# A two-layer attention tower on one core: projections as three 16-bit products, splits on GpSimd, and a fixed table of slots

### What is the reference?

```python
h = emb[tokens] + pe                                    # 16 x 512 x 256
x = layernorm(h)                                        # stage one: T=16, B=512, 16 heads of 16
q, k, v = dora(x, q), x @ k_w.T + k_b, dora(x, v)       # dora: W = m / |V + B A| * (V + B A)
attn = softmax(q k^T / sqrt(16)) over the 16 entries of axis 0
h = h + (attn v) @ out_w.T + out_b
x = layernorm(h)                                        # stage two: B=16, S=512, 16 heads of 16
idx, gates = top_2(relu(mean_s(x) @ gw1.T + gb1) @ gw2.T + gb2), softmax
svd(x, p) = x @ Wm_p.T + sum_k gates_k U_k (S_k * (V_k x)) + b_p
q, k, v = svd(x, q) / sqrt(16), svd(x, k), svd(x, v)
h = h + svd(softmax(q k^T) v, o)                        # attention over 512 tokens of a sequence
```

### What was edited?

- The inputs of the q, k, v and output projections and their weights are each held as a high and a low 16-bit part, and each product becomes three (high x high, high x low, low x high). The pooling sums become two 16-bit products. The transposes of tokens and context take both parts, so they are twice as many, of 16-bit numbers.
- The low and high parts are made by GpSimd (context, weights of stage two), or by ScalarE (high) and GpSimd (low) for the normalised rows of stage one. Stage two's input rows lie in DRAM as the two parts.
- The split of the maxima moves from VectorE to GpSimd (three operations for two), from one buffer to two, and the DMA of their rows moves from ScalarE's queue to SyncE's.
- Main weights and biases of all four projections are scaled ahead by powers of two, with more sums of squares in setup and gating; the exponential and the output rows are scaled back.
- The order worked out by rules is replaced by a table for each engine and stage, giving each token its block.

```diff
--- before.py
+++ after.py
@@ -37,6 +37,7 @@
 FAR = 2.0 ** 15
 TOP, MOST = 2.0 ** 13, 2.0 ** 10
 
+PRODUCTS = ((0, 0), (0, 1), (1, 0))
 PARTS = dict(q=(0, 0, 1), k=(0, 1, 0))
 NPROB = 8
 
@@ -56,6 +57,49 @@
 def place(j):
 
     return j % 2 * 2 + j // 2
+
+
+BANKS = dict(x="T", m="T", q0="A", k0="B", ct1="A", o0="B", o1="A", wo="B", q1="A", k1="B", ct0="B", v0="A", v1="B", t0="A", t1="B", wq="A", wk="B", wv="A", pl="B")
+FIRST = dict(
+    PE="""0:m/0/1 1:pv/-1/3.0,x/-1/3 2:q1_/1/0,q1/1/0 3:ct1/-1/0,o0_/-1/0,o0/-1/0,o1_/-1/0,o1/-1/0 4:m/0/2 5:pv/0/0.0 6:x/0/0
+    7:k1_/1/0,k1/1/0 8:m/0/3 9:pv/0/1.0 10:x/0/1 11:v0_/1/0,v0/1/0,v1_/1/0,v1/1/0 12:m/1/0 13:pv/0/2.0,x/0/2
+    14:ct0/0/0,t0/2/0,t1/2/0 15:q0_/2/0,q0/2/0,k0_/2/0,k0/2/0,pl/-1/0""",
+    DVE="""0:m/0/1 1:x/-1/3 2:pns/2/0,q1/1/0 3:o0/-1/0,o1/-1/0 4:m/0/2 6:lns/-1/0,x/0/0 7:k1/1/0 8:m/0/3 9:pna/2/0 10:x/0/1
+    11:v0/1/0,v1/1/0 12:m/1/0 13:lna/-1/0,x/0/2 15:q0/2/0,k0/2/0,pl/-1/0""",
+    ACT="""1:pv/-1/3.0 2:q1/1/0 3:ct1/-1/0 5:pv/0/0.0 7:k1/1/0 9:pv/0/1.0 10:xs/2/0 13:pv/0/2.0 14:hs/-1/0,ct0/0/0,t0/2/0,t1/2/0
+    15:q0/2/0,k0/2/0""",
+    POOL="""2:cs/-1/3,vc/0/3 3:mh/0/2 6:nm/0/0 7:mh/0/3,cs/0/0 10:xs/2/0,cs/0/1 11:mh/1/0,rb/0/0 13:cs/0/2 14:hs/-1/0,pg/3/0
+    15:mh/1/1,pa/3/0,vc/1/0,vc/1/1,vc/1/2""",
+    SP="""1:sr/0/3,md/0/1,sw/1/0 3:ps/2/0,st/-1/0 5:sr/1/0,md/0/2 7:prep/3/0 9:sr/1/1,md/0/3 10:sw/1/1 11:rs/0/0 13:sr/1/2,md/1/0
+    15:s2/-1/0""",
+)
+SECOND = dict(
+    PE="""1:pv/-1/3.3,m/0/1 5:pv/0/0.0 7:x/-1/3 9:pv/0/0.1 11:q0_/1/0 13:pv/0/0.2,q0/1/0 15:k0_/1/0,k0/1/0 17:pv/0/0.3,m/0/2
+    21:pv/0/1.0,ct1/-1/0,x/0/0 23:o0_/-1/0 25:pv/0/1.1,o0/-1/0 27:o1_/-1/0,o1/-1/0 29:pv/0/1.2,wo_/0/0,wo/0/0
+    31:wv_/1/0,wv/1/0 33:pv/0/1.3,m/0/3 37:pv/0/2.0 39:x/0/1 41:pv/0/2.1 43:q1_/1/0 45:pv/0/2.2,q1/1/0 47:k1_/1/0,k1/1/0
+    49:pv/0/2.3,m/1/0 51:wq_/2/0 53:pv/0/3.0,wq/2/0,x/0/2 55:wk_/2/0 57:pv/0/3.1,wk/2/0,ct0/0/0 59:v0_/1/0
+    61:pv/0/3.2,v0/1/0,v1_/1/0 63:v1/1/0,t0/2/0,t1/2/0""",
+    DVE="""1:m/0/1 7:x/-1/3 13:q0/1/0 15:k0/1/0 17:m/0/2 21:x/0/0 25:o0/-1/0 27:o1/-1/0 29:wo/0/0 31:wv/1/0 33:m/0/3 39:x/0/1
+    45:q1/1/0 47:k1/1/0 49:m/1/0 53:wq/2/0,x/0/2 57:wk/2/0 61:v0/1/0 63:v1/1/0""",
+    ACT="""1:pv/-1/3.3 5:pv/0/0.0 9:pv/0/0.1 13:pv/0/0.2,q0/1/0 15:k0/1/0 17:pv/0/0.3 21:pv/0/1.0,ct1/-1/0 25:pv/0/1.1 29:pv/0/1.2
+    33:pv/0/1.3 37:pv/0/2.0 41:pv/0/2.1 45:pv/0/2.2,q1/1/0 47:k1/1/0 49:pv/0/2.3 53:pv/0/3.0 57:pv/0/3.1,ct0/0/0
+    61:pv/0/3.2 63:t0/2/0,t1/2/0""",
+    POOL="""9:cs/-1/3,vc/0/3 15:mh/0/2,uo/0/0,uv/1/0 23:cs/0/0 31:mh/0/3,wso/0/0,wsv/1/0 41:cs/0/1 47:mh/1/0,uq/2/0,uk/2/0,rb/0/0
+    55:cs/0/2 57:wsq/2/0 59:wsk/2/0 63:mh/1/1,vc/1/0,vc/1/1,vc/1/2""",
+    SP="""3:sr/0/3,md/0/1 5:prep/2/0 15:sw/1/0 19:sr/1/0,md/0/2 31:st/-1/0 35:sr/1/1 37:md/0/3,rs/0/0 47:sw/1/1 49:sr/1/2
+    51:md/1/0""",
+)
+
+
+def rows(table):
+
+    out = []
+    for line in table.split():
+        block, _, names = line.partition(":")
+        for name in names.split(","):
+            kind, ahead, x = name.split("/")
+            out.append((int(block), kind, int(ahead), tuple(map(int, x.split("."))) if "." in x else int(x)))
...
-            if not self.second:
-                out += [("lns", n - 1, 0)] + self.roots(n) + [("lna", n - 1, 0), ("pl", n - 1, 0)]
-            return in_two(out) + [("st", n - 1, 0), ("s2", n - 1, 0)]
+            return self.epilogue()
         out = []
-        for g in range(GROUPS):
-            ahead = lambda d: (n + (g + d) // 4, (g + d) % 4)
-            before = (n, g - 1) if g else (n - 1, 3)
-            started = [tok for tok in [("sr", *ahead(3)), ("md", *ahead(1))] if have(tok[1])]
-            more, late = self.second_work(n, g) if self.second else self.first_work(n, g)
-            turned = [("x", *before)] if have(before[0]) else []
-            first = 1 if self.second or g in (0, 3) else 2
-            items = in_two(started + more[:first] + turned + more[first:])
-            done = 0
-            for k in range(self.blocks):
-                out.append(("s", n, (g, k)))
...
-                    out += items[done:upto]
-                    done = upto
-            out += late
+        work = [row for row in self.work[engine] if have(n + row[2]) and (row[1], n + row[2], row[3]) not in self.before]
+        for block in range(GROUPS * self.blocks):
+            g, k = divmod(block, self.blocks)
+            dm, ahead = divmod(g + 2, GROUPS)
+            out.append(("s", n, (g, k)))
+            if have(n + dm):
+                out.append(("Ms", n + dm, (ahead, k)))
+            out += [(kind, n + of, x) for at, kind, of, x in work if at == block]
         return out
 
...
+    xh = sb("xh", [P, NT, 2 * D], F16)
+    hnT = sb("hnT", [P, KC, 2, TOK], F16)
     ctxS = sb("ctxS", [P, TOK], F32)
     ctxn = sb("ctxn", [P, NT, D], F32)
-    ctxT = sb("ctxT", [P, KC, TOK], F32)
+    ctxh = sb("ctxh", [P, NT, 2 * D], F16)
+    ctxT = sb("ctxT", [P, KC, 2, TOK], F16)
     res = sb("res", [P, NT, D], F32)
     hout = sb("hout", [P, NT, D], F32)
     hnew = sb("hnew", [P, NT, D], F32)
+    hnewh = sb("hnewh", [P, NT, 2 * D], F16)
...
+                dve.wait_ge(s_parts, 4)
 
             @block.scalar
             def _(act):
                 act.wait_ge(s_w, setup.loads)
-                nc.scalar.activation(spare[:, 0:KC], bias_col["a", "q"][:], ACT.Square, accum_out=ssum[:, 2:3]).then_inc(s_square, 1)
...
-                        pe.wait_ge(free["T"], value(use("x", 2 * c + 1)))
-                        to = bank[ph.bank_of[f"ct{c}"]]
-                        for i in range(NT):
-                            last = nc.tensor.transpose(to[:, i * P:(i + 1) * P], ctxn[:, i, c * P:(c + 1) * P], ident[:])
+                        pe.wait_ge(s["ctx_split"], value(lambda m: slot(m, 2 * c + 1) + 1))
+                        to = bank[ph.bank_of[f"ct{c}"]][:].bitcast(F16)
+                        for part_no in range(2):
+                            for i in range(NT):
+                                last = nc.tensor.transpose(to[:, part_no * TOK + i * P:part_no * TOK + (i + 1) * P],
+                                                           ctxh[:, i, part_no * D + c * P:part_no * D + (c + 1) * P], identh[:])
                         last.then_inc(ready[ph.bank_of[f"ct{c}"]], 1)
...
-                                read_out(value, kind, "t0", "t1", *(["w" + a] if second else []))
-                        last = mm(bank[ph.bank_of[kind]][:], W[a][:, kc, c * P:(c + 1) * P], hnT[:, kc, :], start=(kc == 0), stop=(kc == KC - 1))
+                                read_out(value, kind, "t0", "t1")
+                                if second:
+                                    pe.wait_ge(s["w_split"], value(lambda m: split_count(m, a)))
+                        for i, (of_w, of_x) in enumerate(PRODUCTS):
+                            last = mm(bank[ph.bank_of[kind]][:], Wh[a][:, kc, of_w, c * P:(c + 1) * P], hnT[:, kc, of_x, :],
+                                      start=(kc == 0 and i == 0), stop=(kc == KC - 1 and i == 2))
                         if kc == KC - 1:
                             last.then_inc(ready[ph.bank_of[kind]], 1)
                     return f
...
+                            if half == 0 and second:
+                                pe.wait_ge(s["w_split"], value(lambda m: split_count(m, a)))
                             if kind == "o0":
-                                read_out(value, kind, "ct0", "ct1", *(["wo"] if second else []))
+                                read_out(value, kind, "ct0", "ct1")
                         i = 2 * half + piece
                         for kc in range(KC):
-                            last = mm(bank[ph.bank_of[kind]][:, piece * D:(piece + 1) * D], src[:, kc, i * P:(i + 1) * P], W[a][:, kc, :],
-                                      start=(kc == 0), stop=(kc == KC - 1))
+                            for no, (of_w, of_x) in enumerate(PRODUCTS):
+                                last = mm(bank[ph.bank_of[kind]][:, piece * D:(piece + 1) * D], src[:, kc, of_x, i * P:(i + 1) * P],
+                                          Wh[a][:, kc, of_w, :], start=(kc == 0 and no == 0), stop=(kc == KC - 1 and no == 2))
                         if piece:
                             last.then_inc(ready[ph.bank_of[kind]], 1)
                     return f
...
-                    pe.wait_ge(s["hnew_ready"], value(lambda m: m + 1))
+                    pe.wait_ge(s["hnew_split"], value(lambda m: m + 1))
                     for i in range(NT):
-                        last = mm(bank[ph.bank_of["pl"]][0:BATCH, 0:D], mean_sel[:], hnew[:, i, :], start=(i == 0), stop=(i == NT - 1))
+                        for part_no in range(2):
...
                     def f(m, value, _):
                         wait_bank(act, value, kind)
                         if kind == "ct0" and (not isinstance(m, int) or m > 0):
                             act.wait_ge(ready[ph.bank_of["o1"]], value(lambda m: ph.use["o1", m - 1, 0]))
```

(142 more changed lines are left out.)

181 lines of the change are left out of this document (87 added, 94 removed).

### What did one profiled run look like?

One profiled execution on the slowest core, in us unless ns is written; L12 is line 12 of the kernel. 1 busy time (PEld: TensorE's weight loads), 2 busy tenths in 40 slices (PEclk: granted clock), 3 DMA queues, 4 the chain that ended last, 5 costly groups with the idle time before them and its releaser, 6 DMA issues.

```text
span 1929.2 us, 38480 instructions
## 1 busy us (share of the span) xinstructions
PE 1671.9 (87%) x11671; PEld 769.5 (40%) x11671; DVE 1325.3 (69%) x2737; ACT 1039.2 (54%) x1692; POOL 380.5 (20%) x796
## 2 busy tenths in 40 slices
PE   1478888888888873689999999999999999999997
PEld 0245555555555542223333333333333333333332
DVE  3267776677767753577777777777777777777771
ACT  0144444444444441057666666666666666666674
POOL 3242333232333111101111101111111110111100
PEclk9788989898998986789999999999999999999997
DMA  4344645455455321212212222122222222212211
GB/s 117 106 152 151 187 137 161 153 162 168 141 158 159 124 93 35 87 45 68 71 62 69 74 79 74 44 79 74 64 69 64 68 74 78 74 45 80 64 34 33
DMA packets 173743, 182.27 MB, mean 94 GB/s; under 512 B 21184, under 2 KB 165480, under 8 KB 173680
## 3 DMA queue, kind: packets, MB, share of 16 engines
q1 hardware_dynamic: 169072, 172.02, 28.7%
q0 software_dynamic: 3072, 8.39, 1.6%
q10 hardware_dynamic: 1536, 1.05, 0.2%
HBM read 96.20 MB, written 83.89 MB: 93 GB/s over the span
## 4 chain that ended last, share of the span: by engine, by line
PE 40%; DVE 11%; issue 5%; ACT 3%; DMA 1%; DVEq 0%; SPq 0%; ACTq 0%
PE ctxp L579 10%; DVE mf L744 8%; PE sc L514 7%; PE mx L524 5%; PE bankA L631 3%; PE bankB L646 3%; PE bankA L646 3%; PE bankB L631 2%; ACT prob L685 2%; PE bankT L598 1%; DVE mrow L763 1%; PE bankA L657 1%; PE bankB L657 1%; ACT part_k L700 1%; PE bankA L620 1%
## 5 line engine op out<-in xcount | busy, mean ns | idle before, releaser
L685 ACT ACTIVATE prob<-sc,expscale_f 128x512 f32<-128x512 f32 x1024 | 647.4, 687 | 293.5 <-PE sc L514 285.9
L744 DVE TENSOR_REDUCE mf<-mx 128x1 f32<-128x512 f32 x1024 | 645.7, 679 | 46.1 <-PE mx L524 44.1
L524 PE MATMUL mx<-kstack,qstack 56*128 56x512 f16 x1024 | 364.5, 392 | 15.5 <-DVE mf L744 11.8
L514 PE MATMUL sc<-qstack,kstack 58*128 58x512 f16 x1024 | 341.1, 390 | 24.6 <-ACT prob L685 17.7
L685 ACT ACTIVATE prob<-sc,expscale_a 128x512 f32<-128x512 f32 x256 | 171.3, 687 | 224.0 <-PE sc L516 189.2
L579 PE MATMUL ctxp<-prob,vp 128*32 128x512 f32 x2048 | 280.4, 620 | 0.5 <-ACT prob L685 0.5
L746 DVE TENSOR_REDUCE mf<-mx 128x4 f32<-128x512 f32 x256 | 170.4, 676 | 20.1 <-PE mx L526 19.6
L514 PEld LDWEIGHTS sc<-qstack,kstack 58*128 58x128 f16 x1024 | 77.8, 94 | 260.6 <-ACT prob L685 148.4
L863 POOL COPY vp<-vs 128x64 f32<-128x64 f32 x512 | 93.2, 235 | 434.1 <-DVE vs L789 345.9
L869 POOL TENSOR_TENSOR res<-res,bias_fo 128x1024 f32<-128x1024 f32 x16 | 37.7, 2353 | 567.4 <-DMA res<-h_rows 567.4
L631 PE MATMUL bankA<-hnT,w_q 128*128 128x512 f32 x256 | 141.5, 648 | 2.8 <-ACT hnT L714 2.0
(11 more groups left out here) (206 smaller groups left out, 2067.5 us busy)
## 6 DMA issues: line engine op xcount, KB each, us to landing
kstack<-k_stack SPq DMA_DIRECT2D x256, 96.0 KB, 2.3
qstack<-q_stack SPq DMA_DIRECT2D x256, 96.0 KB, 2.3
q_stack<-part_q SPq DMA_DIRECT2D x64, 256.0 KB, 2.2
k_stack<-part_k SPq DMA_DIRECT2D x64, 256.0 KB, 2.4
res<-h_rows SPq DMA_DIRECT2D x32, 512.0 KB, 3.7
pe_t<-in_c_pe SPq DMA_DIRECT2D x16, 512.0 KB, 4.1
h_rows<-emb_t SPq DMA_DIRECT2D x16, 512.0 KB, 2.7
q_stack<-part_q SPq DMA_DIRECT2D x64, 128.0 KB, 2.1
```

The source lines that it names most:

```text
L514: return mm(to[:], kstack[rows, g, jj, t * P:(t + 1) * P], qstack[rows, g, jj, :], start=True, stop=True)
L524: return mm(to[:], qstack[rows, g, jj, t * P:(t + 1) * P], kstack[rows, g, jj, :], start=True, stop=True)
L685: nc.scalar.activation(prob[:, at, :], sc[k % 2][:], ACT.Exp, scale=expscale[fam][:, 0:1]).then_inc(s["exp_done"], 1)
L744: ins = nc.vector.tensor_reduce(mf[:, t, j:j + 1], mx[k % 2][:], AX.X, ALU.max, negate=True)
```

### What were the times without the change?

| | |
|---|---|
| time, median of 3 | 1942.13 us (1938.26 to 1945.59) |
| the profiled execution's own time | 1931.14 us |
| its span, first to last instruction | 1929.2 us |
| mean granted TensorE clock | 0.939 of full speed |
| TensorE matmul busy | 1671.9 us (87%) |
| VectorE busy | 1325.3 us (69%) |
| ScalarE busy | 1039.2 us (54%) |
| GpSimd busy | 380.5 us (20%) |

### What happened to the run time?

The kernel now needs 4.5% more time.

The changed kernel takes 2026.97 us (median of 4, 2023.71 to 2030.37), the kernel before 1940.2 us beside it: a ratio of 1.0447, with a 95% interval of 1.0411 to 1.0483. It is slower by 4.5%.

The account below looks back on a forecast made before the run. The prediction took TensorE to set the pace in steady state, nearly all on the path in stage two and partly in stage one. 1942 - 50 (stage two) - 45 (stage one) + 8 (setup, gating) = 1855 us, range 1790 to 1920 us.

Parts of the forecast that it names:

- half of stage one's saving kept: Stage one: of 89 us shorter TensorE work about half, 45 us, shortens the kernel, given dependency waits and added GpSimd work.
- GpSimd's two passes: Stage one: GpSimd gets two more passes over 1,024 columns an item, 2.4 us each by the residual addition.
- The saving itself: TensorE, projections: six 16-bit products take 1.44 us against 1.98 us for a 32-bit half; 4.3 us an item saved.
- Stage two: 50 us forecast: Stage two: of 69 us gained on TensorE about 50 us is kept.
- VectorE becomes nearly the pace: Stage two: the 69 us gain meets VectorE, busy for 151 of 200 us before, so about 50 us is kept.
- Start-up and gating: 8 us forecast: Setup and gating between the stages: together longer by some 8 us.
- The rival: Stage one: maxima queued on GpSimd stall TensorE about 9 us an item, costing 145 us, ending at 1955 us; slower overall 0.10.

### Why the prediction of 1855 us was wrong

**The main cause.** In the first stage the high and low 16-bit parts of rows and context are made by ScalarE and GpSimd between VectorE's writing and TensorE's reading, and those steps sit in the engines' lists in front of other things that TensorE needs. With that work left out of stage one (VectorE writing the high parts, the low ones zeros) and all else as changed, the kernel took 1948.9 instead of 2027.0 us, and stage one 635.0 instead of 698.7 us. With only the rows unsplit stage one took 653.6 us (the kernel 1969.8), with only the context unsplit 687.3 us (the kernel 2007.9): 45 us for the rows, 11 us for the context, and 7 us that came back only with both. In the order of before the same work cost far more: stage one took 757.0 us with it and 563.9 us without.

How it does so is seen on GpSimd in the changed kernel, in order of time (start us, us, what, idle before it):

```profile
450.99 2.12 POOL L904 TENSOR_TENSOR xh<-xn,xh 128x1024 f16<-128x1024 f32 x1 [3.93 <-ACT xh L701]
453.05 0.40 POOL L889 CAST ctxh<-ctxn 128x256 f16<-128x256 f32 x1
453.63 0.67 POOL L891 TENSOR_TENSOR ctxh<-ctxn,ctxh 128x256 f16<-128x256 f32 x1 [0.18 <-POOL ctxh L889]
454.26 0.25 POOL L878 TENSOR_SCALAR msmall<-mf 128x16 f32<-128x16 f32 x1
454.48 0.25 POOL L879 TENSOR_SCALAR mh<-mf 128x16 f16<-128x16 f32 x1
454.92 0.22 POOL L881 TENSOR_TENSOR mh<-msmall,mh 128x16 f16<-128x16 f32 x1 [0.18 <-POOL mh L879]
```

And VectorE and TensorE in the same microseconds:

```profile
450.93 0.68 DVE L736 TENSOR_REDUCE mf<-mx 128x4 f32<-128x512 f32 x1
...
451.64 1.47 PE L627 MATMUL bankB<-wh_v,hnT 128*128 128x256 f16 x12
...
455.19 0.39 PE L563 MATMUL bankT<-identh,mh 128*8 128x128 f16 x4 [1.75 <-POOL mh L881]
```

GpSimd stood idle for 3.93 us for ScalarE's cast of the rows, then subtracted them for 2.12 us, then split the context, and only then the maxima, for which TensorE had been idle for 1.75 us. VectorE had reduced the last of these maxima at 451.61 us, so they lay ready for 2.65 us. The wait is booked on the maxima, but the row split is what held them. With only the rows unsplit, TensorE's waits for the maxima between 150 and 650 us fell from 25.7 to 17.4 us, and with nothing split to 11.6 us. Moving the maxima alone back to VectorE gave stage one only 10 us (689.2 us) and made the kernel slower, 2057.2 us. ScalarE's cast does the same on its side: the cast of the second set of rows stands right in front of a copy of the context, and TensorE's waits for that copy fell from 16.2 to 8.0 us with the rows unsplit. How much of the cost is ScalarE's and how much GpSimd's was not run apart.

Not all of the cost is a wait. Between 150 and 650 us, the changed kernel and then the one with nothing split in stage one:

```profile
core 0: us, PE busy (x) PEld busy (x) DVE busy (x) ACT busy (x) POOL busy (x), PEclk, DMA share, GB/s
150.00:650.00 500.00, 348.96 (x4392) 224.37 (x4392) 292.87 (x671) 233.11 (x331) 268.73 (x506) 0.89 0.45 138
150.00:650.00 500.00, 360.43 (x4823) 236.28 (x4822) 333.18 (x739) 232.87 (x338) 197.47 (x448) 0.94 0.49 154
```

Worked out for one of the 16 items of stage one (43.7 and 39.7 us, a sixteenth of its length), TensorE is busy for 30.5 us with the splits and 28.6 us without, and idle for 13.2 and 11.1 us. So of the 4.0 us that the splits cost an item, about 2.1 us are idle time; the other 1.9 us are the same products recorded longer, at a granted clock of 0.89 instead of 0.94. A slower VectorE is no part of it: its reductions took 685 ns each with the splits and 683 ns without.

In the order of before the waits can be seen directly. There the pooling product comes right behind its rows, and in the changed kernel put into that order it waited some 7.4 us each time for GpSimd's half of them (74.5 us in 10 times).

**The step that failed: half of stage one's saving kept.** The prediction put 89 us of shorter work on TensorE in stage one and wrote "I keep about half of the 89 us, 45 us". It came out as a loss of 83 us. The prediction priced GpSimd's two passes as load, at the 2.4 us of the residual addition (they took 2.12 us each), and GpSimd had room: it is busy for 54% of 400 to 700 us. What counted was where they stand. A block of normalised rows went from VectorE straight to TensorE; now ScalarE's cast takes 1.04 us and GpSimd's subtraction 2.12 us in between, 3.3 us from the start of one to the end of the other, twice an item. In the new slots TensorE shows no wait for the rows themselves between 150 and 650 us: they are wanted some blocks later. The cost comes through the maxima, the context and the copies that stand behind them. The Trainium skill, "GPSIMD Engine Reference", section "Elementwise — side-by-side cycle accounting", has an addition of 2048 32-bit numbers at 4497 ns; half of that, an estimate of 2.25 us for 1024, agrees with the trace: 2.12 us for this subtraction and 2.36 us for the residual addition.

**The saving itself was sized well.** Six 16-bit products of 512 columns were put at 1.44 us against 1.98 us for the 32-bit ones; they took 1.47 us. With no split work and the order of before, stage one fell from 615.4 to 563.9 us and the kernel to 1873.6 us, with the maxima on GpSimd as in the change. TensorE's busy time of a sixteenth of stage one fell from 32.9 to 28.5 us there, 71 us in all where the prediction had 89, and 51 us of it came through, where the prediction kept 45.

**The new slots were not priced.** The prediction has no term for the table that replaces the order, and the table matters as much as the splits. In the kernel before, it alone made stage one 631.6 instead of 615.4 us. With 16-bit products and no split work it made it 635.0 instead of 563.9 us, so that the shorter products gave nothing in it. Almost all of these 71 us are idle time of TensorE, 11.1 us of a sixteenth of stage one against 6.8 us. TensorE's waits of 150 to 700 us in the new slots, with nothing to split, begin like this:

```profile
PE bankT L573 <- ACT ctxS L682: 35.5, 53, 0.9
PE bankA L586 <- DVE part_q L769: 27.8, 14, 2.1
PE bankB L654 <- DVE part_k L769: 20.3, 13, 1.6
PE sc L491 <- DVE mf L742: 17.3, 11, 1.7
```

The part_q and part_k lines are the context transposes behind q1 and the pooling behind k0, each needing the bank that the projection before it has just filled; together they are some 3.5 us of a sixteenth of stage one, and in the order of before neither is among TensorE's waits. That the slots cost by putting such pieces into one block is read from these waits; no run moved a single piece. With the splits in place, though, the same slots are 58 us better than the old order (698.7 against 757.0 us): what they cost and what they shelter from the splits go together.

**Stage two: 50 us forecast, 31.5 us measured.** The saving was there: of a sixteenth of stage two TensorE was busy for 66.5 us before and 61.1 us in the changed kernel, 87 us in all where 69 were forecast. Less of it came through. The reason given, that VectorE becomes nearly the pace, is not what the changed kernel shows: VectorE is busy for 77% of 1100 to 1300 us and TensorE for 92%. TensorE's weight loads between 1300 and 1500 us waited less for VectorE's maxima and more for ScalarE's exponentials (before, then changed):

```profile
PEld sc L514 <- ACT prob L685: 26.0, 45, 1.1
PEld mx L524 <- DVE mf L744: 25.5, 69, 0.5
```

```profile
PEld sc L486 <- ACT prob L668: 36.2, 69, 1.0
PEld mx L496 <- DVE mf L734: 11.6, 30, 0.6
```

With the maxima split on VectorE again and everything else as changed, the waits for the maxima were back at 26.6 us, and stage two took 1092.8 us, no less than the 1089.1 us of before. So with the new slots the whole gain hangs on taking two short operations off VectorE. Whether the order of before would have let the shorter products through in stage two was not run.

**Start-up and gating: 8 us forecast, 17 + 26 us measured.** The prediction had one small term for both. What it left out is the chains. In start-up the row split stands in front of each of the first two items, and the first maxima wait on GpSimd behind the gather of embedding rows. Between the stages GpSimd makes each factor of the gated weights, waits for TensorE and VectorE, and splits the sum, one projection after another:

```profile
881.97 2.07 PE L638 MATMUL bankA<-uc_q,vall_q 128*128 128x256 f32 x4 [0.25 <-ACT hnT L692]
887.99 2.04 PE L638 MATMUL bankB<-uc_k,vall_k 128*128 128x256 f32 x4 [3.95 <-POOL uc_k L860]
893.97 2.05 PE L638 MATMUL bankA<-uc_v,vall_v 128*128 128x256 f32 x4 [3.94 <-POOL uc_v L860]
```

These three ran back to back in the kernel before:

```profile
769.90 2.07 PE L657 MATMUL bankA<-uc_q,vall_q 128*128 128x256 f32 x4
771.77 1.26 PE L657 MATMUL bankB<-uc_k,vall_k 128*128 128x256 f32 x4
772.87 1.03 PE L657 MATMUL bankA<-uc_v,vall_v 128*128 128x256 f32 x4
```

At the start of the changed kernel TensorE waited for the first maxima:

```profile
116.94 0.59 PE L563 MATMUL bankT<-identh,mh 128*8 128x128 f16 x4 [9.62 <-POOL mh L881]
```

**The rival** that the prediction named was a stall of TensorE for the maxima, held on GpSimd behind a pass over the rows and behind the gather, 9 us an item, ending at 1955 us. The engine, what stands in front and the direction were right. The size was not: TensorE waited for the maxima 25.7 us in 500, some 2 us an item, and the rest of the loss came from other waits, the slots and the clock. The sum was off too: 1955 us comes out only if all 89 us of stage one are kept beside the stall; on the forecast of 1855 us, 145 us more make 2000 us, which is nearer to the 2027 us measured.

**The clock fell along.** TensorE's granted clock over 400 to 700 us went from 0.93 to 0.86 of full speed, that is, more of the time at 1.2 and less at 2.4 GHz, while its busy time fell from 253 to 212 of 300 us. Over 150 to 700 us the clock was 0.89 in the changed kernel (TensorE busy for 386 of 550 us) and 0.94 with nothing split (397 us). In the kernel before it was 0.93 (470 us), and 0.98 with the new slots alone (444 us), so the busy share of a long stretch doesn't tell the clock. The Trainium skill says it in "TensorE: Matmul & The Clock Gate", section "What's actually happening": "the default state is throttled, and activity releases the throttle"; the changed kernel, less busy and lower in its clock than the kernel before, agrees with that. No run sets the clock apart from the waits; the 1.9 us of longer products an item above are the nearest figure, some 30 us of stage one.

### What carries over to other kernels?

Price a helper step by where it stands in the chain, not by the load of the engine that does it: an engine that is busy for half the time can still stand idle for its input with other steps lined up behind it, and hold them all back. When a wait names one step, look at what its engine did just before. And a saving on the busiest engine should be tried in more than one order of work: here the same shorter products, with the maxima on GpSimd and nothing to split, were worth 51 us of the first stage in one order and nothing in the other. A new order is a change of its own and wants a term of its own in the forecast.

### What did the runs show of the hardware that was not expected?

- Small scalings, subtractions and copies on GpSimd took much the same time whatever their size: 0.25 us for 128x8, 0.22 to 0.26 us for 128x16, 0.23 us for a copy of 128x64. 0.18 us passed before one that waited for the one before it, and the three operations that split the maxima took 0.9 us.
- A copy of 128x1024 16-bit numbers from a bank by ScalarE took 1.02 us, one of 128x512 32-bit numbers 0.59 us: the same bytes, and the time went with the number of elements.
- Four 32-bit transposes of 128x128 took 0.63 us and eight 16-bit ones 0.62 us, so carrying two parts cost TensorE nothing in the transposes; it cost ScalarE 0.43 us in each copy behind them.
